# The last group's second modulation: from eight GpSimd operations to four VectorE operations

**Trace summary.** The page is one execution under the profiler, slowest core; times in us unless marked ns, Lnnn a source line. Parts: engine busy times, 40 slices in busy tenths (PEclk is TensorE's granted clock), DMA queues, the critical chain, the costliest instruction groups (busy, mean ns, idle before and its releaser), DMA issues.

```text
span 728.2 us, 16234 instructions
## 1 busy us (share of the span) xinstructions
PE 691.3 (95%) x4856; PEld 639.0 (88%) x4856; DVE 503.5 (69%) x1751; ACT 420.5 (58%) x1058; POOL 400.8 (55%) x321
## 2 busy tenths in 40 slices
PE   4799999999999999999999999999999999999991
PEld 1578888888888888999999999999999999999991
DVE  5869779997979778677654565566684574665551
ACT  4555655566463656667564666566675665656560
POOL 1165535786758376557763455365664455454353
PEclk9899999999999999999999999999999999999997
DMA  8370011302102322446443543666544635434432
GB/s 296 109 251 25 34 59 52 111 31 88 67 24 81 131 82 61 154 118 170 105 106 63 123 76 63 130 179 175 126 70 72 183 73 124 74 62 71 75 67 37
DMA packets 50605, 72.80 MB, mean 100 GB/s; under 512 B 5968, under 2 KB 42396, under 8 KB 50528
## 3 DMA queue, kind: packets, MB, share of 16 engines
q0 software_dynamic: 16480, 27.28, 20.3%
q1 hardware_dynamic: 34048, 44.60, 19.5%
HBM read 48.85 MB, written 23.01 MB: 99 GB/s over the span
## 4 chain that ended last, share of the span: by engine, by line
PE 70%; DVE 9%; DMA 7%; issue 6%; POOL 5%; ACT 1%; DVEq 0%; POOLq 0%; SPq 0%; ACTq 0%
PE yb L1097 20%; PE mm L992 19%; PE mm L1087 18%; PE yb L1017 6%; DMA out_x<-ysb,tokb 4%; POOL gbr L658 2%; DMA gbr<-mod_rows,xm 2%; PE tp L1078 2%; PE tp L1051 1%; PE tp L1007 1%; POOL disp_x L622 1%; DVE ytmp L1539 1%; DVE ysb L1547 1%; POOL out_x L663 1%; DMA h2all<-in_L_wmod 1%
## 5 line engine op out<-in xcount | busy, mean ns | idle before, releaser
L924 ACT ACTIVATE hh<-mm,vT 128x256 fp32r<-128x256 f32 (+1 forms) x288 | 135.5, 470 | 133.5 <-PE mm L1087 129.8
L663 POOL DMA_INDIRECT out_x<-ysb,tokb x68 | 110.0, 1617 | 164.5 <-DVE ysb L1547 119.3
L1518 DVE TENSOR_TENSOR hl<-mm,hh 128x256 fp32r<-128x256 f32 (+1 forms) x288 | 116.0, 406 | 91.3 <-ACT mm L925 88.6
L1087 PE MATMUL mm<-fh,SH 128*128 128x256 f32 x576 | 164.3, 285 | 6.5 <-DVE hl L1518 6.3
L1087 PE MATMUL mm<-fh,SL 128*128 128x256 f32 x576 | 161.0, 280 | 0.0
L1087 PE MATMUL mm<-fl,SH 128*128 128x256 f32 x576 | 161.0, 280 | 0.0
L1097 PE MATMUL yb<-SH,hh 128*128 128x256 f32 x544 | 155.8, 286 | 0.0
L1097 PE MATMUL yb<-SH,hl 128*128 128x256 f32 x544 | 152.5, 280 | 0.0
L1097 PE MATMUL yb<-SL,hh 128*128 128x256 f32 x544 | 152.5, 280 | 0.0
L925 ACT ACTIVATE mm<-mm,vT 128x256 f32<-128x256 f32 (+1 forms) x288 | 126.7, 440 | 0.0
L1087 PEld LDWEIGHTS mm<-fh,SH 128*128 128x128 f32 x576 | 109.2, 190 | 9.8 <-DVE hl L1518 8.9
(11 more groups left out here) (226 smaller groups left out, 1160.3 us busy)
## 6 DMA issues: line engine op xcount, KB each, us to landing
xin<-disp_x SPq DMA_DIRECT2D x74, 132.0 KB
wraw<-in_L_ffn_W SPq DMA_DIRECT2D x8, 1024.0 KB, 5.9
h2all<-in_L_ffn_W SPq DMA_DIRECT2D x8, 1024.0 KB, 5.6
xb<-in_L_attn_x SPq DMA_DIRECT2D x8, 512.0 KB, 4.4
out_x<-x2b SPq DMA_DIRECT2D x8, 512.0 KB, 4.3
mb<-mod_rows SPq DMA_DIRECT2D x3, 768.0 KB, 6.2
wraw<-in_L_attn_W_ugg SPq DMA_DIRECT2D x1, 1536.0 KB, 12.1
gbr<-mod_rows,xm POOLq DMA_INDIRECT x74
```

Of the source, the lines that this page charges most:

```text
L663: e.indirect_dma_start(out=out_rows, out_offset=bass.IndirectOffsetOnAxis(ap=tokb[:, j:j + 1], axis=0), in_=ysb[:, j, :], in_offset=None, ...
L924: e.activation(hh[:, f, c_], mm[f % 4][:, c_], ACT.Gelu_apprx_tanh, bias=bias)
L1087: i = e.matmul(mm[f % 4][:, 0:TE], a[:, k, f * 128:(f + 1) * 128], b[:, k, :], start=(k == 0 and t == 0), stop=(k == 1 and t == 2))
L1518: e.tensor_tensor(hl[:, f, w_], mm[f % 4][:, w_], hh[:, f, w_].bitcast(F32), ALU.subtract)\
```

**Starting point.**

- median of 3 runs: 730.32 us (729.97 to 731.31)
- profiled execution, its own time: 729.95 us
- its span in the trace: 728.2 us
- TensorE matmul busy: 691.3 us (95%)
- VectorE busy: 503.5 us (69%)
- ScalarE busy: 420.5 us (58%)
- GpSimd busy: 400.8 us (55%)
- mean granted TensorE clock: 0.989

**Reference program.**

```python
mod = (_silu(c) @ wmod).reshape(B, 6, 1, -1)
sa, ca, ga, sb, cb, gb = (mod[:, 0], mod[:, 1], mod[:, 2], mod[:, 3], mod[:, 4], mod[:, 5])
h = layernorm(x) * (1 + ca) + sa
x = x + ga * attn(h, ...)                  # a gated linear recurrence with projections
h = layernorm(x) * (1 + cb) + sb           # the modulation that the change moves, for 1/8 of the tokens
# FFN: top 2 of 8 experts for each token
gate = softmax(h @ Wg + bg); top-2 scores, renormalised
out  = sum over experts e of (gelu(h @ W1[e] + b1[e]) @ W2[e] + b2[e]) * weight[e]
x = x + gb * out
```

**Patch.** The last group's modulation becomes a generator of the VectorE program. Each half is one multiply and one add over two row blocks at once, with the modulation rows broadcast, in place of a multiply and an add per row block. The steps stand in the second early tile: the multiply and add of the first half behind the low parts of f = 2 and f = 3, those of the second half behind f = 4 and f = 5, ahead of the routing steps there. GpSimd goes from its first output add straight to the gather.

```diff
@@ GpSimd program
-            def ln2_modulate_half(half):
-                g = NG - 1
-                b = g // 2
-                e.wait_ge(S["x2_scaled_last"], half + 1)
-                for j in range(4 * g + 2 * half, 4 * g + 2 * half + 2):
-                    hv = h2all[:, j, 0:D]
-                    link(e, e.tensor_tensor(hv, hv, mod(b, 4), ALU.mult), "pool_own")
-                    i = e.tensor_tensor(hv, hv, mod(b, 3), ALU.add)
-                i.then_inc(S["h2_ready_last"], 1)
@@
                 add_first()
-                if i == 0:
-                    ln2_modulate_half(0)
-                    ln2_modulate_half(1)
                 if i >= 2:
                     next_send()
@@ VectorE program
+            def ln2_modulate_half(half):
+                g = NG - 1
+                b = g // 2
+                e.wait_ge(S[f"mod_loaded{b % 3}"], 16 * (b // 3 + 1))
+                e.wait_ge(S["x2_scaled_last"], half + 1)
+                hv = h2all[:, 4 * g + 2 * half:4 * g + 2 * half + 2, 0:D]
+                yield from lk(e, e.tensor_tensor(hv, hv, bc(mod(b, 4), 2), ALU.mult), "dve_c")
+                e.tensor_tensor(hv, hv, bc(mod(b, 3), 2), ALU.add).then_inc(S["h2_ready_last"], 1)
@@
             places, shares = place(g - 1), gate_weights(g - 1)
+            scaled = [ln2_modulate_half(half) for half in range(2)]
@@
                     if i == 1 and f == 0:
                         weave(spread)
+                    if i == 1 and f in (2, 3):
+                        some(1, scaled[0])
+                    if i == 1 and f in (4, 5):
+                        some(1, scaled[1])
                     if i == 1 and f >= 2:
                         some(2, places)
                         some(1, shares)
```

**Estimate beforehand.** TensorE was taken to set the pace, with ScalarE and VectorE close behind. A 1.6 us stall less 0.3 us absorbed gave +1.3 us: 731.6 us predicted, range 729.9 to 733.2.

**Outcome.** The edit hardly moved the run time (+0.18%).

| | before | after |
|---|---|---|
| median | 730.58 us (33 runs, 729.29 to 732.13) | 731.90 us (33 runs, 730.59 to 733.28) |
| ratio, 95% interval | | 1.0018 [1.0013, 1.0024] |
| span of the profiled execution | 728.2 us | 730.1 us |
| VectorE busy | 503.5 us | 505.2 us |
| GpSimd busy | 400.8 us | 395.3 us |

The kernel after is 1.3 us slower (0.95 to 1.75 us by the interval). The spans of the two profiled executions differ by 1.9 us.

What follows compares the result with a forecast made beforehand.

Steps and rivals of the forecast that it cites:

- freeing some 6 us of GpSimd gains nothing: Second early tile: gather comes some 6 us earlier, VectorE's 1.67 us wait goes, TensorE had no idle time behind it; counted nothing.
- The add of the first half ends near 310.0: Second early tile: VectorE's add, now behind the fourth low part starting at 308.44, ends near 310.0 with a little saved.
- TensorE stalls about 1.6 us: Second early tile: TensorE, at the first half's transposes at 308.39, waits about 1.6 us for VectorE's add.
- "little": Second early tile: a little VectorE time saved ahead of the first half's add, included in its end near 310.0.
- A 0.3 us wait of the last early tile: Last early tile: an existing 0.3 us wait may absorb some of TensorE's 1.6 us stall.
- 1 to 2 us of VectorE's time comes back: VectorE's small operations, long beside GpSimd's arithmetic, shorten without it: an estimated 1 to 2 us against 2.7 us added.
- The sum: Whole kernel: 1.6 us stall less 0.3 us absorbed, +1.3 us; the tiles behind are bound by TensorE and only move.
- worst case: Nothing comes back from GpSimd's arithmetic, all 2.7 us delay the next tile's low rows, and the end is at 733.0.

**Why the prediction was right.**

The main cause: VectorE's add of the first half, placed behind the fourth low part of the tile, ends at 309.74 us, while TensorE is ready for the transposes that read it at about 308.5. TensorE's weight loads wait 1.28 us there, and nothing behind gives more than a little of it back: from the tile's own transposes before to those behind, 1.10 us are lost. TensorE is busy 69.98 of the 70 us from 320 to 390, so the later tiles only move. Behind this wait lies a second limit, VectorE's added load, which costs about as much when the wait is taken away alone. The kernel went from 730.58 to 731.90 us, ratio 1.0018 [1.0013, 1.0024]; 731.6 was predicted.

- *TensorE did not wait for GpSimd's modulation, so freeing some 6 us of GpSimd gains nothing.* Right. GpSimd's gather came 6.06 us earlier (304.97 instead of 311.03), VectorE's 1.67 us wait for it vanished, and the kernel was not faster. Nor did it gain where neither of VectorE's limits was left: with GpSimd freed, the second half's operations left out and the transposes one step later the ratio was 1.0002 [0.9992, 1.0013]. In the profile of the kernel before, the chain of work that ended last ran from 304.75 to 354 us mostly through GpSimd, its issues and its transfers (GpSimd's share of the whole chain was 5%, after the change 2%). That chain is followed backward through whatever released each step last; here it lay beside a TensorE that was busy 69.86 of the 70 us from 320 to 390, so little could be won by shortening it. In this case the busy time of TensorE, and not the chain, told what the move was worth.
- *The add of the first half ends near 310.0 and TensorE stalls about 1.6 us.* Right in kind, somewhat large: it ended at 309.74, in an execution that was 0.17 us late before the stretch, and the wait was 1.28 us. More came back ahead of the add than the "little" that was forecast: two small operations went from 0.37 and 0.49 to 0.15 and 0.17 us, 0.54 us in sum, so the low part behind the multiply started only 0.22 us later (308.66 instead of 308.44), and 0.17 of that the execution had been late already.
- *A 0.3 us wait of the last early tile may absorb some of it.* The size holds, the place does not. What vanished is a wait of 0.24 us for the third tile's low rows, which TensorE had in the kernel before at 314.31. The only wait of the forecast's size, 0.34 us at 354.87, is in the sixth of the eight early tiles; it shrank to 0.23 us. That is no sign of lateness absorbed: it was 0.23 and 0.24 us too in two experiments that lost no time, and 0.34 us in the one that lost most.
- *1 to 2 us of VectorE's time comes back when GpSimd does no arithmetic.* Right, at the upper end, and needed. Six small operations went from 0.56, 0.37, 0.49, 0.48, 0.67 and 0.38 us to 0.21, 0.15, 0.17, 0.15, 0.16 and 0.13, in sum 1.98 us, against 2.71 us of new work. With GpSimd doing eight operations of the old size whose result nothing reads, the kernel took 734.22 us against 730.69 before (ratio 1.0048 [1.0031, 1.0065]), and the add itself took 1.00 instead of 0.68 us.
- *The sum.* The forecast was 1.6 less 0.3, the traces show 1.28 less 0.24, that is 1.04 us, and the timed difference was 1.3 us (0.95 to 1.75). That the forecast met the time so closely is in part luck: both terms were too large, and the traces place only about 1.0 of the 1.3 us.
- *What the prediction did not see.* It named one limit and used VectorE's load only as its worst case. The load is a second limit of about the same size, hidden behind the first. With the transposes one step later the wait before them was gone, but TensorE waited 0.60 us for a low part and 0.58 us for the next tile's low rows, against a single wait of 0.24 us for low rows before, and the kernel was as slow (731.65 us against 730.69, ratio 1.0015 [1.0006, 1.0025]). With the second half's two operations left out, and the transposes in their place, the wait of 1.28 us stayed and so did the loss (732.13 us against 731.13, ratio 1.0015 [1.0006, 1.0025]). With both changes the loss was gone (730.83 us against 731.13, ratio 1.0002 [0.9992, 1.0013]). The losses do not add: time that TensorE spends before the transposes is time in which VectorE catches up.
- Putting halves back on GpSimd agrees. With only the second half on VectorE there was no loss (730.41 us against 730.69, ratio 0.9995 [0.9986, 1.0004]): the add of the first half is in time there, and the load is halved. With only the first half there, and GpSimd at work beside it, the loss grew (732.78 us against 730.69, ratio 1.0032 [1.0019, 1.0045]).

The intervals of the experiments are 0.1 to 0.2% to either side, 0.7 us and more, so most of the ratios alone are weak; the traces, in which the distance from the transposes of the second tile's rows to those of the fourth's stood at 28.00 us before and 29.10 us after, at 29.12 and 29.03 us with one limit taken away, and at 27.76 with both, carry the finding. These are single executions each, but the distance to the next tile's transposes is 11.94 or 11.95 us in all of them.

**What to carry to other kernels.**

Work moved from an engine with slack to one that runs just behind the pacemaker is priced by two times: when its result is due, and how late the engine's ordinary work then becomes. Look for both before the move; when one is removed and the time stays, the other may have taken over, and only the two together tell. Where work was split between GpSimd and VectorE, it went well here when GpSimd had the part that is due first and VectorE started its own at 309.43, after GpSimd's arithmetic had ended at 307.81 (730.41 us), and badly the other way round (732.78 us, with both at work at the same time).

**What the runs showed of the hardware.**

Beside arithmetic of GpSimd, six of VectorE's small operations took longer, and not in proportion: each ends within 0.03 us of the end of the GpSimd operation that runs. In the kernel before, from VectorE's and from GpSimd's timeline:

```profile
308.77 0.14 DVE L1531 TENSOR_REDUCE wB<-wsl 128x2 f32<-128x4 f32 x1
308.83 0.48 DVE L1387 SCALAR_TENSOR_TENSOR base<-base 128x2 f32<-128x2 f32 x1
```

```profile
307.75 0.74 POOL L607 TENSOR_TENSOR h2all<-h2all,mb 128x256 f32<-128x256 f32 x1
308.56 0.74 POOL L608 TENSOR_TENSOR h2all<-h2all,mb 128x256 f32<-128x256 f32 x1
```

The L1387 row ends at 309.31, with GpSimd's second row at 309.30, and takes 0.48 us instead of 0.15. The 128x36 operation ahead of it started at 308.03, took 0.49 us instead of 0.17, and ended at 308.52, with GpSimd's first row at 308.49. The reduction between the two is as short as ever (0.14 us in both kernels), and so is the low part with one input in PSUM (0.41 us with and without GpSimd's arithmetic). The Trainium skill, "SBUF — State Buffer", section "Who interferes with whom", says that VectorE instructions with two SBUF inputs, and copies, casts and tensor_scalar in the modes that use both ports, exclude a GpSimd instruction that reads SBUF and are excluded by it for a whole instruction, while a tensor_reduce, or an instruction with at most one SBUF input outside those modes, is not. The trace agrees for the operations named here.

I had not expected that the exclusion hits so hard both ways with large operations: with the second half on GpSimd, one GpSimd operation took 1.25 instead of 0.74 us beside VectorE's 0.68 us multiply, and VectorE's add took 1.00 instead of 0.68. Beside GpSimd's issue of an indirect DMA (308.35 to 309.98 in the kernel after) VectorE's operations kept their time: 0.17 us for 128x36, 0.68 for the add. It is not quite free in every run: with the transposes one step later the cast of two numbers took 0.28 us beside such an issue, instead of 0.16.
